# Decoder layer on one core: y accumulated by DMA, another order in the prologue, and K and V projected ahead of part 2's transpositions

## The diff under test

GpSimd no longer adds to `y` with an instruction; it issues a DMA of 512 KB that accumulates `state` into `y`, and `drive` and the first gate wait for that DMA. In the prologue the first K head goes alone into both halves of `kt`, so that the first scores do not wait for the other heads and their doubling; the convolution, the table copies, the weight loads, the statistics of the later rows of x and the write and load of B and C take other places in their engines' order. On PE the K or V projection of the next group stands directly behind the next unit's scores.

```diff
@@ -195,6 +195,7 @@
         k_pool = [sem(f"k_pool{r}") for r in range(2)]
+        k_first = [sem("k_first_sp"), sem("k_first_pool")]
         k_in = [sem(f"k_in{r}") for r in range(2)]
@@ -232,7 +233,7 @@
         hc_done = sem("hc_done")
-        state_free = sem("state_free")
+        y_sum = [sem(f"y_sum{e}") for e in range(EB)]
         x1_done = sem("x1_done")
@@ -269,6 +270,17 @@
+        def move_first_k(queue, c):
+            queue.wait_ge(rope_add, 1)
+            for to in (0, HD):
+                queue.dma_start(kt[to + c * HALF:to + (c + 1) * HALF, 0, 0, :], rc[0:HALF, 0, c, :]
+                                ).then_inc(k_first[c], 16)
+        def k_sp_due(j):
+            return 16 * (k_moves * (j // 2 + 1) - (2 if j % 2 == 0 else 0))
         def move_k(queue, j, heads, landed):
@@ -304,9 +316,10 @@
-                sp.wait_ge(k_sp[j % 2], 16 * k_moves * (j // 2 + 1))
+                sp.wait_ge(k_sp[j % 2], k_sp_due(j))
                 sp.wait_ge(k_pool[j % 2], 16 * k_moves * (j // 2 + 1))
-                sp.dma_start(kt[HD:P, j % 2, :, :], kt[0:HD, j % 2, :, :]).then_inc(k_in[j % 2], 16)
+                i = 0 if j else 1
+                sp.dma_start(kt[HD:P, j % 2, i:, :], kt[0:HD, j % 2, i:, :]).then_inc(k_in[j % 2], 16)
@@ -338,26 +351,29 @@
-            move_k(sp, 0, range(KG // 2), k_sp)
+            load_wq(sp, 2)
+            move_first_k(sp, 0)
             move_q(sp, 0, range(GRP // 2), q_sp)
+            move_k(sp, 0, range(1, KG // 2), k_sp)
+            load_wq(sp, 4)
             double_k(0)
...
                 load_wk(1)
-            load_wq(sp, 4)
-            load_wq(sp, 5)
-            sp.wait_ge(xdbl_sb, 2)
-            sp.dma_start(bc_scratch, xdbl[DR:XR, :]).then_inc(bc_out, 16)
-            sp.wait_ge(bc_out, 16)
-            load_bc(0)
             for u in range(UNITS):
...
                     double_k(u // KG + 1)
-                if u < 2:
-                    load_wq(sp, 6 + u)
+                if u < 3:
+                    load_wq(sp, 5 + u)
+                if u == 1:
+                    sp.wait_ge(xdbl_sb, 2)
+                    sp.dma_start(bc_scratch, xdbl[DR:XR, :]).then_inc(bc_out, 16)
+                if u == 2:
+                    sp.wait_ge(bc_out, 16)
+                    load_bc(0)
                 if u == 2:
@@ -404,8 +420,6 @@
             ln_rstds(0, 1, 1)
-            pool.sem_inc(state_free, 2)
             def add_rope(f):
@@ -415,17 +429,18 @@
                 pool.wait_ge(hc_done, v + 1)
-                pool.wait_ge(state_free, v + 1)
-                nc.gpsimd.tensor_tensor(y[:, v % 2, :], y[:, v % 2, :], state[:, v % 2, :], ALU.add
-                                        ).then_inc(state_free, 1)
+                if v >= 2:
+                    pool.wait_ge(y_sum[v % 2], 16 * (v // 2))
+                nc.gpsimd.dma_start(y[:, v % 2, :], state[:, v % 2, :], accum_op=ALU.add).then_inc(y_sum[v % 2], 16)
             add_rope(("k", 0))
-            move_k(nc.gpsimd, 0, range(KG // 2, KG), k_pool)
+            move_first_k(nc.gpsimd, 1)
             add_rope(("q", 0))
             move_q(nc.gpsimd, 0, range(GRP // 2, GRP), q_pool)
-            ln_rstds(1, B, 2)
+            move_k(nc.gpsimd, 0, range(KG // 2, KG), k_pool)
             add_rope(("q", 1))
             move_q(nc.gpsimd, 1, range(GRP // 2, GRP), q_pool)
+            ln_rstds(1, B, 2)
@@ -514,6 +529,7 @@
                     act.wait_ge(ssm_ready, 5)
+                    act.wait_ge(bc_out, 16)
                 act.wait_ge(decay_free, v + 1)
@@ -533,8 +549,6 @@
             nc.scalar.activation(rstd2[:], eps[:], ACT.Silu).then_inc(act_warm, 1)
-            load_wq(nc.scalar, 2)
-            load_wq(nc.scalar, 3)
@@ -556,14 +570,15 @@
+            copy_xt(0)
             first_tap(0)
-            copy_xt(0)
             act.wait_ge(tab_ps, 1)
...
             first_tap(1)
+            load_wq(nc.scalar, 3)
             silu_u(0)
@@ -588,8 +603,6 @@
                         nc.scalar.activation(y[:, e, :], state[:, e, :], ACT.Ln).then_inc(sp_l, 1)
-            act.wait_ge(bc_out, 16)
@@ -703,7 +716,10 @@
                     else:
-                        dve.wait_ge(k_sp[i % 2], 16 * k_moves * (i // 2 + 1))
+                        if i == 0:
+                            dve.wait_ge(k_first[0], 16 * 2)
+                            dve.wait_ge(k_first[1], 16 * 2)
+                        dve.wait_ge(k_sp[i % 2], k_sp_due(i))
                         dve.wait_ge(k_pool[i % 2], 16 * k_moves * (i // 2 + 1))
@@ -732,13 +748,13 @@
-            def convolve(e):
+            def convolve(e, lags):
...
                 src = ps_so[:, 2 * e:2 * e + 2, :].rearrange("p h (b s) -> p (h b) s", b=B // 2)
-                for lag in range(1, DC):
+                for lag in lags:
                     if lag > 1:
@@ -753,15 +769,16 @@
             dve.wait_ge(par_in, 16)
-            convolve(0)
+            convolve(0, (1,))
             dve.wait_ge(tab_sb, 4)
...
             rope(("q", 0))
-            convolve(1)
+            convolve(0, range(2, DC))
+            convolve(1, range(1, DC))
+            rope(("q", 1))
+            negmax(0)
             dve.wait_ge(x_in[1], 16)
             ln_stats(1, B)
-            rope(("q", 1))
-            negmax(0)
             ln_apply(1, B, 2)
@@ -798,7 +815,8 @@
                 dve.wait_ge(bc_in[n % 2], (n // 2 + 1) * 32)
-                dve.wait_ge(state_free, v + 1)
+                if v >= 2:
+                    dve.wait_ge(y_sum[v % 2], 16 * (v // 2))
                 nc.vector.tensor_tensor(state[:, v % 2, :], du[:, v % 2, :], bc[:, n % 2, 0, :], ALU.mult
@@ -984,7 +1002,8 @@
             scale_attn(UNITS - 2)
-            dve.wait_ge(state_free, UNITS + 2)
+            for e in range(EB):
+                dve.wait_ge(y_sum[e], 16 * NS)
             gate_z(0)
@@ -1015,10 +1034,10 @@
-            def project_ctx(e):
+            def project_ctx(e, halves):
                 pe.wait_ge(ctx_in, 32)
-                for h in range(2):
+                for h in halves:
                     nc.tensor.matmul(ps_so[:, 2 * e + h, :], inproj[:, e * P:(e + 1) * P],
@@ -1069,7 +1088,11 @@
                 pe.wait_ge(q_pool[r], 16 * q_moves * (u // 2 + 1))
-                pe.wait_ge(k_in[j % 2], 16 * (j // 2 + 1))
+                if u == 0:
+                    pe.wait_ge(k_first[0], 16 * 2)
+                    pe.wait_ge(k_first[1], 16 * 2)
+                else:
+                    pe.wait_ge(k_in[j % 2], 16 * (j // 2 + 1))
@@ -1178,16 +1201,17 @@
-            project_ctx(0)
+            project_ctx(0, (0,))
             transpose_x(0)
+            project_ctx(0, (1,))
             pe.wait_ge(tab_in, 16 * (1 + TB))
...
             last.then_inc(tab_ps, 1)
-            project_ctx(1)
             fill(("k", 0))
             fill(("q", 0))
+            project_ctx(1, range(2))
             fill(("q", 1))
@@ -1216,6 +1240,10 @@
                     project_dt(1)
+                if u % KG == 1 and u // KG + 1 < GROUPS:
+                    fill(("k", u // KG + 1))
+                if u % KG == 2 and u // KG + 1 < GROUPS:
+                    fill(("v", u // KG + 1))
                 transpose_p(u, 2)
@@ -1226,10 +1254,6 @@
                     out_project(b - 1, (g,))
-                if u % KG == 1 and u // KG + 1 < GROUPS:
-                    fill(("k", u // KG + 1))
-                if u % KG == 2 and u // KG + 1 < GROUPS:
-                    fill(("v", u // KG + 1))
                 values(u)
```

## What the kernel has to compute

```python
# x: (4, 256, 256); 32 heads, 8 KV heads, head size 64; state space layer with 256 channels, 16 states
x = x + attention(layernorm(x))        # rope on q and k, causal softmax, grouped KV heads, @ Wo.T
z = layernorm(x)
u = silu(conv4(ctx @ in_proj.T) + conv_b)
dt, B, C = split(x_proj @ u)
delta = softplus(dt_proj @ dt + dt_bias)
for n in range(16):                    # per channel e: a recurrence over time t
    h[t] = h[t - 1] * exp(-delta[t] * exp(A_log[e, n])) + delta[t] * u[t] * B[n, t]
    y[t] += C[n, t] * h[t]
x = x + (y + D * u) * silu(z)
x = x + down(silu(gate(layernorm(x))) * up(layernorm(x)))   # int weights, hidden 704
```

## The kernel as it stood

| | before |
|---|---|
| median of three runs | 469.43 us |
| profiled execution | 470.13 us, span 468.3 us, granted PE clock 0.962 |
| PE busy | 390.7 us (83%) |
| VectorE (DVE) busy | 380.0 us (81%) |
| ScalarE (ACT) busy | 266.4 us (57%) |
| GpSimd (POOL) busy | 231.9 us (50%) |
| 183 to 233 us | DVE 47.07, PE 40.83, POOL 31.38, ACT 29.66 us busy, DMA share 0.30 |
| DMA issues of 512 KB for bc (32) | 4.6 us median from issue to landing |
| scans, drives, products with C | units 5 to 30, from about 95 to 406 us |

### One profiled run, no edit

One profiled execution on the slowest core, in us unless ns is written; L12 is line 12 of the kernel. 1 busy time (PEld: TensorE's weight loads), 2 busy tenths in 40 slices (PEclk: granted clock), 3 DMA queues, 4 the chain that ended last, 5 costly groups with the idle time before them and its releaser, 6 DMA issues.

```text
span 468.3 us, 7732 instructions
## 1 busy us (share of the span) xinstructions
PE 390.7 (83%) x2605; PEld 311.4 (66%) x2636; DVE 380.0 (81%) x479; ACT 266.4 (57%) x775; POOL 231.9 (50%) x260
## 2 busy tenths in 40 slices
PE   4648998887999599967998699958988569899997
PEld 2434776766778477755776587746867448688885
DVE  1666567889998999899989998997899998666532
ACT  1435789766866467636764576555635456833221
POOL 2362252367657565846664577556375458311000
PEclk9979999999999989998999799979999889999999
DMA  9636546352433034333142331430314311000000
GB/s 224 119 77 122 122 87 203 126 162 52 131 102 78 18 106 139 94 118 114 36 123 46 113 114 46 136 112 24 113 29 129 98 39 25 0 2 24 22 24 22
DMA packets 50615, 40.64 MB, mean 87 GB/s; under 512 B 32296, under 2 KB 42736, under 8 KB 50576
## 3 DMA queue, kind: packets, MB, share of 16 engines
q1 hardware_dynamic: 38560, 32.64, 24.5%
q0 software_dynamic: 5120, 5.25, 5.0%
q10 hardware_dynamic: 6896, 2.25, 2.2%
HBM read 26.36 MB, written 1.18 MB: 59 GB/s over the span
## 4 chain that ended last, share of the span: by engine, by line
PE 32%; DVE 27%; issue 23%; POOL 10%; ACTq 2%; ACT 2%; DMA 2%; SPq 1%; DVEq 0%; POOLq 0%
DVE nmax L724 7%; DVE state L802 7%; PE ps_so L1077 5%; PE ps_p L1290 5%; PE ps_p L1064 5%; DVE state L809 5%; PE ps_so L1273 5%; POOL rc L413 4%; PE ps_p L1175 3%; PE ps_r L1129 3%; POOL y L419 2%; POOL qt L269 2%; PE ps_so L1157 2%; POOL kt L280 2%; ACTq L255 1%
## 5 line engine op out<-in xcount | busy, mean ns | idle before, releaser
L490 ACT ACTIVATE prob<-ps_so,nmax 128x256 f32<-128x256 f32 (+1 forms) x256 | 104.7, 445 | 72.6 <-DVE nmax L724 72.6
L419 POOL TENSOR_TENSOR y<-y,state 128x1024 f32<-128x1024 f32 x32 | 82.9, 2589 | 60.8 <-DVE state L815 60.6
L413 POOL TENSOR_TENSOR rc<-rc,rs 128x512 f32<-128x512 f32 x40 | 56.6, 1414 | 100.8 <-DVE rs L712 62.0
L809 DVE TENSOR_TENSOR_SCAN state<-decay,state 128x1024 f32<-128x1024 f32 x32 | 95.1, 2971 | 1.1
L1064 PE MATMUL ps_p<-xt_all,wq 128*128 128x256 f32 x256 | 65.7, 400 | 10.6 <-DVE rs L716 5.8
L724 DVE TENSOR_REDUCE nmax<-ps_so 128x2 f32<-128x512 f32 (+1 forms) x96 | 60.3, 683 | 15.8 <-PE ps_so L1088 15.8
L1157 PE MATMUL ps_so<-pt,vv 128*64 128x256 f32 x256 | 45.5, 433 | 29.9 <-ACT pt L496 29.9
L269 POOL DMA_DIRECT2D qt<-rc x128 | 63.5, 502 | 12.2 <-POOL rc L413 9.1
L496 ACT ACTIVATE pt<-ps_r 128x512 f32<-128x512 f32 x96 | 53.4, 590 | 27.7 <-PE ps_r L1129 22.7
L1175 PE MATMUL ps_p<-wo,attn_t 128*128 128x256 f32 x256 | 61.2, 386 | 8.3 <-DVE x L832 8.3
L1064 PEld LDWEIGHTS ps_p<-xt_all,wq 128*128 128x128 f32 x256 | 47.6, 196 | 24.3 <-DVE rs L716 7.8
(11 more groups left out here) (107 smaller groups left out, 518.0 us busy)
## 6 DMA issues: line engine op xcount, KB each, us to landing
bc<-bc_scratch SPq DMA_DIRECT2D x32, 512.0 KB, 4.6
qt<-rc SPq DMA_DIRECT2D x128, 32.0 KB, 2.0
qt<-rc POOLq DMA_DIRECT2D x128, 32.0 KB, 1.8
kt<-kt SPq DMA_DIRECT2D x8, 256.0 KB, 3.0
wo<-wo_t SPq DMA_DIRECT2D x1, 2048.0 KB, 9.5
wq<-wqkv_t SPq DMA_DIRECT2D x24, 64.0 KB, 3.1
kt<-rc SPq DMA_DIRECT2D x32, 32.0 KB, 2.0
kt<-rc POOLq DMA_DIRECT2D x32, 32.0 KB, 1.7
```

What stands on the lines that cost most here:

```text
L413: nc.gpsimd.tensor_tensor(rc[:, r % 2, :, :], rc[:, r % 2, :, :], rs[:], ALU.add).then_inc(rope_add, 1)
L419: nc.gpsimd.tensor_tensor(y[:, v % 2, :], y[:, v % 2, :], state[:, v % 2, :], ALU.add).then_inc(state_free, 1)
L490: nc.scalar.activation(o, i, ACT.Exp, bias=nmax[:, r, c:c + 1], accum_out=rsum[:, r, GRP + head:GRP + head + 1]).then_inc(exp_done, 1)
L809: nc.vector.tensor_tensor_scan(state[:, v % 2, :], decay[:, v % 2, :], state[:, v % 2, :], 0.0, ALU.mult, ALU.add).then_inc(decay_free, 1)
```

## On the chip

The changed kernel takes 446.43 us (median of four runs) against 469.36 us beside it: 22.9 us faster by the medians. The execution profiled after, 442.86 us, is the shortest of its four, so the two traces lie 27.2 us apart.

A forecast was written before the change was run, and what follows sets the result against it. VectorE was taken to set the pace over units 5 to 30 (busy 47.07 of 50 us), PE close behind at 82%. The sum was 469.4 - 15 - 1 - 5 + 3 = 451 us, range 440 to 467.

The forecast's parts named there:

- VectorE relieved by 22 us, 15 us of it on the path: Units 5 to 30: without GpSimd's y additions stretching scans and drives, VectorE saves about 22 us, 15 of them counted.
- Prologue 5 us: Prologue waits for K's doubling (6.03 us) and B and C's write (5.01 us) vanish; 5 of 11 us counted.
- K and V projected earlier, 1 us gained: Projecting K earlier keeps VectorE from waiting for PE but moves 2 us of PE work before part 2: 1 us gained.
- 3 us given back in the tail: At the end, VectorE waits before the first gate for the last y transfer (4.6 us, addition 2.589): 3 us lost.
- The way to the other side: Transfer takes twice 4.6 us, q and drive wait, 1 us in each of 26 units: 477 us; chance of slower 0.15.

## Afterwards

### Why the prediction was right in direction and range, and which terms were off

The main cause was named rightly. GpSimd's addition to y stretched VectorE's scans (the recurrences over time; ahead of each stands a `drive`, behind it the product with C). With the accumulating DMA as the only change the kernel took 451.14 us instead of 469.71, 18.6 us less (ratio 0.9575, 0.9516 to 0.9635), and all 32 scans took 2.29 us instead of 2.97 on average. With the addition replaced by two fills of the same block, which leaves the sum out, reads nothing and takes 1.95 us on GpSimd against 2.37, the kernel took 443.89 us, so GpSimd's time of that length was harmless. Behind this stands what the Trainium skill has in "SBUF — State Buffer", section "Who interferes with whom": a VectorE instruction with two SBUF inputs contends with a GpSimd instruction that reads SBUF, and not with one that only writes it. This case's traces agree: 4.33 and 4.60 us for scans beside the addition, 3.24 beside the rope addition in the kernel with fills, 2.29 beside the fills, and each of the ten stretched scans before ended 2.14 to 2.16 us behind the end of the addition, as if all of it had been put behind it.

Term by term:

- **VectorE relieved by 22 us, 15 us of it on the path.** This is the term that was mis-sized, and more in its first step. VectorE's busy time fell by 32.6 us: 21.8 in the scans, 6.6 in the drives, 4.8 in the products with C, less 0.6 elsewhere. The prediction left the products out and took 9 of 31 us of stretching in scans and drives to stay with the rope addition; only some 2 us stayed, in the drives (41.3 us against 32 times 1.22), and the scans have no excess left. The second step, the share of the path, was a smaller miss: from unit 10 to 31 the kernel with the DMA alone gained 24.8 us (265.6 to 240.8) where scans, drives and products were 31.6 us shorter, about four fifths where two thirds were counted. The share is not the same everywhere. All stretched scans sat in the six units with two scans, and there the stretch was on the path one for one: with the fills, and so without transfers to wait for, these six intervals shrank by 23.8 us where the scans and products in them were 23.7 us shorter. In the changed kernel the interval from unit 11 to 12 shrank by 4.4 us where 4.33 - 2.29 and 4.60 - 2.29 make 4.35, and the six together by 20.6 of its 26.9 us. In the other fifteen intervals its drives and products were 7.9 us shorter and the time 6.3.
- **Prologue 5 us.** Alone it measured 1.9 us (467.85 against 469.71, ratio 0.9952, 0.9926 to 0.9978). The first scores did start 7.4 us earlier, more than the 5 counted; the step that failed is that this lead would last. The first loads of B and C, moved to unit 2, now stand directly ahead of the 2 MB load of wo, and the moves of q for unit 5 stand behind both: its scores waited 3.8 us for q and the lead fell from 7.4 to 3.2 us. In the kernel before, the load of wo was issued behind moves of q, and the scores waited for no q there. With wo loaded four units later in the changed kernel unit 5 came at 84.5 us instead of 88.7, but the load then stood ahead of the moves of q of a later unit, whose scores waited 2.7 us, and the total was 446.61 us, unchanged. So in both places tried, the load ahead of moves of q cost the lead. Whether it would last with the load directly behind these moves, or in pieces, was not tried.
- **K and V projected earlier, 1 us gained.** On the kernel before it cost 0.6 us (470.29, ratio 1.0027): it puts 2 us of PE work in front of part 2's transpositions of the probabilities, and ScalarE waited longer ahead of its copies of these (44.6 us in all instead of 27.7); that this wait is the 0.6 us is not shown. On the changed kernel, moving them back gave 447.37 against 446.43 us, with overlapping intervals: open, and small in either case.
- **3 us given back in the tail.** The tail behind the last unit's reciprocal is 63.4 us in the four traces without the transfer (the kernel before, the fills, the prologue alone, the K and V place alone). With the transfer it is 65.3 us in the changed kernel, 66.8 with K and V moved back, 67.9 with wo loaded later and 67.9 with the DMA alone. VectorE waits 4.3 us for the last transfer, before 1.8 for the last addition. The term has the right size, between the 1.9 and the 4.5 us seen.
- **The way to the other side** was that the transfer takes 9.2 us and holds up q and the drive, 1 us in every unit. It took 5.8 us as a median (4.6 to 9.4), the drive waited for it 6.4 us in all, four times, and the moves of q landed in 2.3 and 2.1 us as medians of the two queues, before in 2.0 and 1.8. A cost of this kind is there but small: of the 7.3 us between the kernels with fills and with transfers, 4.5 lie in the tail. The price put on this way, 477 us, is also added up wrongly: 451 and 26 us make 477 with the 15 us gained; without them it is 492.

With the terms as measured, 18.6 for the DMA with its tail, 1.9 for the prologue and -0.6 for K and V give 19.9 of the 22.9 us. The rest, 3 us, is left open: it is of the size of the spread of the runs and of the gain that the K and V place may have once VectorE is faster. That the forecast of 451 us lay within 5 us of the measured 446.43 is in part luck: the DMA with its tail was counted 6.6 us too low (15 less 3 in the tail, against 18.6), the prologue and the K and V place together 4.7 us too high, and the two errors offset each other.

### What to carry to other kernels

Before moving a two-input elementwise operation to GpSimd to relieve VectorE, compare the shortest and the mean duration of VectorE's instructions with two SBUF inputs: a scan that takes 2.29 us alone and 4.60 beside it shows that the relief is paid back on VectorE, and an accumulating DMA did the same sum for 0.93 us of GpSimd's issue time. In this kernel such a stretch counted in full in the units where VectorE ran through two scans without waits, and for 6.3 of 7.9 us in the others. When a transfer is moved earlier or later in a queue, look at what megabyte load it then stands beside, since small moves behind it carry the critical data.

### What the runs showed of the hardware that was not expected

- The accumulating DMA of 512 KB, SBUF to SBUF, landed in 5.8 us as a median, against 4.9 us for the plain load of 512 KB of bc in the same kernel. Although it also reads y, it took less than twice the load's time.
- In a unit with two scans the transfer for the first of them was issued only at 249.30 us, after 2.25 us in which GpSimd showed nothing to wait for; VectorE's second scan ended at 249.23. Whether the issue waited for the scan was not tried; at 202.53 us one was issued during a scan. From GpSimd's and VectorE's timelines:

```profile
249.30 0.92 POOL L434 DMA_DIRECT2D y<-state  x1 [2.25 <-issue]
```

```profile
246.94 2.29 DVE L827 TENSOR_TENSOR_SCAN state<-decay,state 128x1024 f32<-128x1024 f32 x1
...
256.79 1.23 DVE L820 TENSOR_TENSOR state<-du,bc 128x1024 f32<-128x1024 f32 x1 [2.37 <-DMA y<-state]
```

- The times with the DMA alone spread more: 445.95 to 451.59 us in four runs, against 443.72 to 444.30 with the fills. In the tail of the profiled executions the granted PE clock differs. Over the whole tail it is 1.00 in the changed kernel (65.3 us), and 0.97, 0.95 and 0.94 with K and V moved back (66.8), with the DMA alone (67.9) and with wo loaded later (67.9). In the first stretch of it: 1.00 from 375.8 to 391 us in the changed kernel, 0.80 from 381.5 to 399 with the DMA alone; in both PE waited in this stretch for the first gate, and so for the last transfer. The stretches, their length, the busy time of PE, PEld, DVE, ACT and POOL, the granted clock, the DMA share and GB/s, of the changed kernel and then of the DMA alone:

```profile
375.80:391.00 15.20, 12.01 (x76) 9.70 (x75) 7.59 (x17) 7.78 (x13) 1.77 (x3) 1.00 0.19 36
```

```profile
381.50:399.00 17.50, 14.33 (x75) 11.12 (x75) 7.29 (x17) 7.78 (x13) 1.75 (x3) 0.80 0.16 31
```

VectorE's wait for the last transfer was 4.3 us in both, so the clock did not follow from it alone; what decides it was not tried.
